# A new order of the second attention's work: key projections in two column pieces, norms and row maxima at other places

### Which function is being tuned?

```python
def _L0_attn_b_ref(X, Wq, bq, Wk, bk, Wv, bv, Wo, bo):
    H = 16                                   # heads of 16 columns
    Q = (X @ Wq.T + bq).reshape(B, S, H, d_head) * scale
    K = (X @ Wk.T + bk).reshape(B, S, H, d_head) * scale
    V = (X @ Wv.T + bv).reshape(B, S, H, d_head)
    scores = jnp.einsum('bqhd,bkhd->bhqk', Q, K)
    scores = jnp.where(causal[None, None], scores, -jnp.inf)
    attn = jax.nn.softmax(scores.astype(jnp.float32), axis=-1)
    out = jnp.einsum('bhqk,bkhd->bqhd', attn, V).reshape(B, S, D)
    return out @ Wo.T + bo

x = x + attn_a(_layernorm(x))
x = x + ffn(_layernorm(x))
x = x + _L0_attn_b_ref(_layernorm(x), ...)
x = x + ffn(_layernorm(x))
```

### What does the change do?

The list is rewritten, and one kind of piece is new. J projects the first two tiles (256 columns) of the late half of the keys into a bank that is then held; K of the late half projects only the other two tiles into the same bank. The norm N and transpose X of the last tiles stand at other places, the late score pairs S are interleaved with the key spreading, seven instead of five late pairs stand before the first T, and later ones, with G and M, have fixed places between the steps. O stands one step earlier.

```diff
@@ -187,38 +187,36 @@
     beside_down = [("K", 0, 0), ("Q", 0, 0), ("V", 0, 0), ("q", 0, 0)] + spread_keys(0, 0)
     beside_down += [("D", 0, 0), ("K", 0, 1), ("Q", 0, 1), ("V", 0, 1), ("N", 0, 4)] + pairs(0, EARLY_MB)
     beside_down += [("D", 0, 1), ("X", 0, 4), ("q", 0, 1)] + spread_keys(0, 1)
-    beside_down += [("N", 0, 5), ("D", 0, 2), ("V", 0, 2), ("X", 0, 5)] + pairs(1, EARLY_MB) + [("N", 0, 6), ("D", 0, 3), ("X", 0, 6)]
-    rest = [("V", 0, 3)] + pairs(2, EARLY_MB) + [("N", 0, 7), ("X", 0, 7), ("Q", 1, 0), ("K", 1, 0)] + pairs(3, EARLY_MB)[:1]
-    rest += [("q", 1, 0), ("Q", 1, 1)] + pairs(3, EARLY_MB)[1:]
+    beside_down += [("N", 0, 5), ("D", 0, 2), ("V", 0, 2), ("X", 0, 5)] + pairs(1, EARLY_MB) + [("N", 0, 6), ("D", 0, 3)]
+    early = pairs(2, EARLY_MB) + pairs(3, EARLY_MB)
     late = [pairs(g, LATE_MB) for g in range(GROUPS_B)]
-    rest += spread_keys(1, 0)[:2] + late[0][:1] + [("q", 1, 1), ("K", 1, 1)] + late[0][1:2] + spread_keys(1, 0)[2:] + late[0][2:]
-    rest += [("G", 0, 0)] + late[1][:1] + [("M", 0, 0)]
-    last = spread_keys(1, 1)
-    extra = {(0, 0): last[:2], (0, 1): [("V", 0, 4), ("V", 0, 5)], (0, 3): [("V", 0, 6), ("V", 0, 7)], (0, 5): last[2:],
-             (1, 4): [("R", 0, 0)], (1, 6): [("R", 0, 1)]}
+    keys = [spread_keys(1, f) for f in range(HALVES)]
+
+    rest = early[:1] + [("X", 0, 6), ("V", 0, 3), ("J", 1, 0), ("N", 0, 7), ("X", 0, 7), ("J", 1, 1)] + early[1:2]
+    rest += [("Q", 1, 0), ("Q", 1, 1), ("K", 1, 0), ("q", 1, 0)] + early[2:3] + [("K", 1, 1), ("q", 1, 1)] + early[3:]
+    rest += late[0][:1] + keys[0][:1] + late[0][1:2] + keys[0][1:2] + late[1][:1] + keys[0][2:3] + late[1][1:2]
+    rest += late[0][2:3] + keys[0][3:] + late[0][3:] + [("G", 0, 0)] + late[1][2:3] + [("M", 0, 0)]
+    after = {(0, 0): keys[1][:1] + late[1][3:], (0, 1): [("V", 0, 4), ("V", 0, 5), ("G", 0, 1)] + late[2][:1],
+             (0, 2): keys[1][1:2], (0, 3): late[2][1:2] + [("V", 0, 6), ("V", 0, 7)], (0, 4): keys[1][2:3] + [("M", 0, 1)],
+             (0, 5): keys[1][3:] + late[2][2:3], (0, 7): late[2][3:],
+             (1, 0): [("G", 0, 2)], (1, 1): late[3][:1], (1, 2): late[3][1:2], (1, 3): [("M", 0, 2)], (1, 4): late[3][2:3],
+             (1, 6): late[3][3:], (1, 7): [("G", 0, 3)],
+             (2, 1): [("M", 0, 3)], (2, 4): [("R", 0, 0)], (2, 6): [("R", 0, 1)]}
     pieces = 2 * J_PAIRS
     for g in range(GROUPS_B):
-        more = (late[g + 1][1:] if g + 1 < GROUPS_B else [])
         for j in range(pieces):
             rest.append(("T", g, j))
-            rest += extra.get((g, j), [])
             before, j2 = divmod(g * pieces + j - 2, pieces)
             if before >= 0 and j2 % 2 == 0:
                 rest.append(("Z", before, j2 // 2))
             before, j2 = divmod(g * pieces + j - 3, pieces)
+            rest += after.get((g, j), [])
             if before >= 0 and j2 % 2 == 0:
                 rest.append(("W", before, j2 // 2))
-            if more and j % 2 == 0:
-                rest.append(more.pop(0))
-                if not more:
-                    rest.append(("G", 0, g + 1))
             if j == 1 and g > 0:
                 rest.append(("C", 0, g - 1))
-            if j == 3 and g > 0:
+            if j == 2 and g > 0:
                 rest.append(("O", 0, g - 1))
-            if j == 7 and g + 1 < GROUPS_B:
-                rest += late[g + 2][:1] if g + 2 < GROUPS_B else []
-                rest.append(("M", 0, g + 1))
     g = GROUPS_B - 1
     rest += [("Z", g, J_PAIRS - 1), ("W", g, J_PAIRS - 1), ("C", 0, g), ("O", 0, g)]
     return beside_down, rest
@@ -235,15 +233,23 @@
 
 def banks_b():
 
-    banks, before, user = {}, {}, {}
+    banks, before, user, held = {}, {}, {}, []
     at, ring = 0, (0, 1)
     for piece in ORDER_B:
-        if piece[0] in "XKQkqVRSMO":
-            n = 2 if piece[0] == "S" else 1
-            banks[piece] = [ring[(at + i) % len(ring)] for i in range(n)]
-            at += n
+        if piece[0] == "K" and piece[1] == 1:
+            banks[piece], before[piece] = banks["J", 1, piece[2]], []
+            user[banks[piece][0]] = piece
+            held.remove(banks[piece][0])
+        elif piece[0] in "XJKQkqVRSMO":
+            banks[piece] = []
+            while len(banks[piece]) < (2 if piece[0] == "S" else 1):
+                if ring[at % len(ring)] not in held:
+                    banks[piece].append(ring[at % len(ring)])
+                at += 1
+            if piece[0] == "J":
+                held += banks[piece]
             before[piece] = [user.get(b) for b in banks[piece]]
-            user.update({b: piece for b in banks[piece]})
+            user.update({b: ("K", 1, piece[2]) if piece[0] == "J" else piece for b in banks[piece]})
         if piece == FIRST_X[-1]:
             at, ring = 2, tuple(range(6))
         if piece == ("M", 0, 0):
@@ -1538,16 +1544,19 @@
                 def project(piece):
 
                     kind, c, f = piece
-                    if kind == "K":
-                        wait(pe, q.xnT_ready, CHUNK * (c + 1))
-                        src, col, n = [xnT_b[c][:, k, :] for k in range(KC)], DIM + f * P, NT
+                    if kind == "Q":
+                        wait(pe, q.own_T_ready, CHUNK * (c + 1))
+                        src, col, cols = [xnT_own[:, k, c * P:(c + 1) * P] for k in range(KC)], f * P, slice(0, P)
                     else:
-                        wait(pe, q.own_T_ready, CHUNK * (c + 1))
-                        src, col, n = [xnT_own[:, k, c * P:(c + 1) * P] for k in range(KC)], f * P, P
+                        tiles = {"J": (0, 2), "K": (2 * c, CHUNK)}[kind]
+                        cols = slice(tiles[0] * P, tiles[1] * P)
+                        wait(pe, q.xnT_ready, CHUNK * c + tiles[1])
+                        src, col = [xnT_b[c][:, k, cols] for k in range(KC)], DIM + f * P
                     for k in range(KC):
-                        last = nc.tensor.matmul(PS[:, BANKS_B[piece][0], 0:n], w_qkv_b[:, k, col:col + P], src[k],
+                        last = nc.tensor.matmul(PS[:, BANKS_B[piece][0], cols], w_qkv_b[:, k, col:col + P], src[k],
                                                 start=(k == 0), stop=(k == KC - 1))
-                    last.then_inc(q.split_in, 1)
+                    if kind != "J":
+                        last.then_inc(q.split_in, 1)
 
                 def picked(kind, i):
                     return pick[:, kind, i, :, :, :].rearrange("p a b d -> p (a b d)")
@@ -1649,13 +1658,13 @@
                 pe.wait_ge(s_in.pick, 1 + 6)
                 for piece in BESIDE_DOWN + PLAN_B:
                     what, a, b = piece
-                    if what in "KQkqVRSMO":
+                    if what in "JKQkqVRSMO":
                         free_banks(pe, piece)
                     if what == "D":
                         down_tile(b)
                     elif what == "X":
                         transpose_tile_b(q, b)
-                    elif what in "KQ":
+                    elif what in "JKQ":
                         project(piece)
                     elif what == "k":
                         keys(a, b)
```

### What did one profiled run look like?

How to read it: one execution, slowest core, us unless ns; L and a number is a source line. 1 busy time by engine, 2 the same in 40 slices (tenths; PEclk the granted TensorE clock), 3 DMA queues, 4 the chain that set the end, 5 groups by cost and what they waited for, 6 DMA issues and landing times.

```text
span 519.7 us, 8697 instructions; the slowest of 8 cores (513.5 to 519.7 us)
## 1 busy us (share of the span) xinstructions
PE 447.2 (86%) x2960; PEld 246.3 (47%) x2984; DVE 347.5 (67%) x1129; ACT 265.2 (51%) x420; POOL 84.0 (16%) x113
## 2 busy tenths in 40 slices
PE   0775769899999999999999999999989796887787
PEld 0441222333333333333332358798868554544487
DVE  2686878999999999999992164643535646765333
ACT  2472415467676767667677753513553134435332
POOL 9400020041412314150403012000000000000000
PEclk9996788999999999999999999989989977978879
DMA  6223100102020201002000000000000000000000
GB/s 185 75 83 119 59 23 0 39 22 60 11 73 2 75 9 56 26 23 59 3 2 3 0 2 1 0 1 0 1 1 1 1 1 0 1 2 1 1 1 21
DMA packets 16603, 13.57 MB, mean 26 GB/s; under 512 B 3888, under 2 KB 15152, under 8 KB 16560
## 3 DMA queue, kind: packets, MB, share of 16 engines
q1 hardware_dynamic: 15248, 12.56, 8.0%
q10 hardware_dynamic: 1312, 0.46, 0.3%
HBM read 10.46 MB, written 2.36 MB: 25 GB/s over the span
## 4 chain that ended last, share of the span: by engine, by line
PE 63%; DVE 17%; issue 8%; ACT 6%; DMA 4%; SPq 0%; ACTq 0%; DVEq 0%
PE PS L1477 16%; PE PS L1384 11%; PE PS L1351 9%; PE PS L1368 8%; DVE mx L982 5%; DVE masked L976 3%; PE PS L1548 2%; DMA w_qkv_a<-in_w_qkv_a 2%; PE PS L1637 2%; PE PS L1392 2%; PE PS L1623 2%; PE PS L1435 1%; PE PS L1593 1%; PE PS L1577 1%; ACT work L714 1%
## 5 line engine op out<-in xcount | busy, mean ns | idle before, releaser
L714 ACT ACTIVATE work<-PS 128x1024 f32<-128x1024 f32 (+1 forms) x192 | 146.9, 811 | 85.0 <-PE PS L1368 83.8
L976 DVE CUSTOM_DVE_ANT_0 masked<-PS,mask_wide 128x128 bf16<-128x128 f32 (+3 forms) x256 | 112.9, 485 | 14.7 <-PE PS L1351 13.1
L1351 PE MATMUL PS<-KT,QT 96*128 96x512 bf16 (+3 forms) x384 | 110.5, 347 | 8.4 <-DVE mx L982 3.5
L1368 PE MATMUL PS<-QT,KT 128*128 128x512 bf16 (+3 forms) x360 | 87.4, 329 | 5.5 <-DMA QT<-mT 2.3
L982 DVE TENSOR_REDUCE mx<-PS 128x1 f32<-128x512 f32 x128 | 83.1, 684 | 8.0 <-PE PS L1351 7.8
L1384 PE MATMUL PS<-work,V 128*32 128x512 f32 (+3 forms) x768 | 82.9, 505 | 0.6 <-POOL work L604 0.3
L604 POOL TENSOR_SCALAR_AFFINE_SELECT work<-work 128x512 f32<-128x512 f32 x64 | 40.9, 638 | 223.2 <-ACT work L714 223.2
L1351 PEld LDWEIGHTS PS<-KT,QT 96*128 96x128 bf16 x384 | 32.1, 99 | 89.9 <-DVE mx L976 39.1
L1368 PEld LDWEIGHTS PS<-QT,KT 128*128 128x128 bf16 x384 | 35.2, 99 | 31.2 <-ACT work L714 7.1
L1075 DVE TENSOR_TENSOR h_sb<-gate_sb,PS 128x512 f32<-128x512 f32 (+1 forms) x24 | 14.3, 598 | 35.4 <-ACT gate_sb L745 35.4
L745 ACT ACTIVATE gate_sb<-PS 128x512 f32<-128x512 f32 (+1 forms) x24 | 12.6, 527 | 48.7 <-PE PS L1477 48.7
(11 more groups left out here) (156 smaller groups left out, 633.0 us busy)
## 6 DMA issues: line engine op xcount, KB each, us to landing
scratch_a<-attn_mem SPq DMA_DIRECT2D x4, 512.0 KB, 3.8
w_piece<-in_w_gate_up SPq DMA_DIRECT2D x8, 256.0 KB, 2.5
QT<-scratch_a SPq DMA_DIRECT2D x16, 96.0 KB
x<-in_x SPq DMA_DIRECT2D x2, 512.0 KB, 9.0
QT<-scratch_a SPq DMA_DIRECT2D x16, 64.0 KB
w_piece<-in_w_down SPq DMA_DIRECT2D x4, 256.0 KB, 2.8
w_qkv_b<-in_w_qkv_b SPq DMA_DIRECT2D x1, 768.0 KB, 7.3
QT<-scratch_a SPq DMA_DIRECT2D x16, 32.0 KB
```

The costliest lines, as they stand in the source:

```text
L714: nc.scalar.activation(PT[:, step % 3, 2 * half:2 * half + 2, off:NT], PS[:, 2 * half:2 * half + 2, off:NT], ACT.Exp, scale=SCALE_A).then_ ...
L976: last = nc.vector.tensor_tensor_reduce(out=masked[:, (len(UNITS) * g + n) % 2, x0 * w:(x0 + 1) * w], in0=PS[:, bank, x0 * w:(x0 + 1) * w] ...
L1351: last = nc.tensor.matmul(dst, QT[0:MAX_ROW, g % 3, i // CHUNK, h, i % CHUNK * P:(i % CHUNK + 1) * P], KT[0:MAX_ROW, g, k0:k0 + w], start= ...
L1368: last = nc.tensor.matmul(PS[:, h, off:NT], KT[:, g, j * P:(j + 1) * P], QT[:, g % 3, c, h, off:NT], start=True, stop=True)
```

### How fast was the old version?

| what | value |
|---|---|
| time, median of 3 runs | 521.52 us (520.89 to 522.63) |
| the profiled execution's own time | 521.75 us |
| its span (slowest core, core 2) | 519.7 us |
| spans of the eight cores | 513.5 to 519.7 us |
| TensorE busy | 447.2 us, 86% |
| VectorE busy | 347.5 us, 67% |
| ScalarE busy | 265.2 us, 51% |
| mean granted clock of the cores | 0.911 to 0.934 |
| last down tile's matmuls end | 408.6 us |
| first step T begins | 435.4 us |
| last output transposes end, second attention | 488 us |

### What was expected?

The prediction took TensorE's waits for VectorE, and its half-speed clock, to hold up the stretch. 521.5 - 3.6 (opening) - 3.4 (steps) = 514.5 us; clock losses that merely move made it 515.0 us, range 510.0 to 519.5.

### Did it help?

Change in run time: -2.8%.

The changed kernel takes 509.85 us (median of 4 runs, 504.25 to 511.46) against 522.08 us (the three executions of the table above and a fourth, 526.43 us): ratio 0.972, interval 0.966 to 0.978, so 12.2 us faster by the medians. Medians are over all executions of a kernel, while the ratios leave out slow ones, here that of 511.46 us, in which one die ran longer at a lower clock. The prediction was 515.0 us with a range of 510.0 to 519.5; the gain is 1.9 times the forecast 6.5 us.

A forecast was written before the change was run, and what follows sets the result against it.

The forecast's parts named there:

- 3.6 us in the opening: Last down tile to first step, 26.76 us before: less waiting, clock and spread maxima, minus two added pairs, gain 3.6 us.
- 3.4 us in the steps: Steps of the attention groups: hidden maximum additions (about 3.6 us) and half a negation, less one added pair, gain 3.4 us net.
- less 0.5 us: Whole stretch: clock losses that merely move raise the expected time from 514.5 to 515.0 us.
- The norm's wait of 3.0 us: Opening: TensorE's wait before the last normalised tile nearly goes, as the norm moves ahead by two maxima; about 2.3 us gained.
- Two more score pairs in front of the first step: Opening: two pairs of the next group's scores cost 2 x 1.29 = 2.6 us of VectorE time.
- The 1.9 us put down for the clock: Opening: clock 0.86 means about 7.5 us at half speed, 3.7 us lost; less idle time gives back half, 1.9 us.
- the 2 us for maxima spread earlier: Opening: maxima spread earlier among the projections save about 2 us more.
- the first column piece would fill TensorE's wait: Opening: the first column piece of a key projection fills the rest of the norm's wait, within the 2.3 us gain.
- moved work only fills gaps elsewhere, so I count 3.4 us net: Steps: work moved between groups brings no gain of its own, leaving 3.4 us net.
- The waits for additions: Steps: of 4.8 us in four maximum additions to the queries, early transposes hide three, about 3.6 us.
- The negation: Counted in the steps: TensorE's wait of 2.2 us for one negation, perhaps half of it gained.
- The strongest way to the other side: Opening and steps: a 2.6 us later first step and new TensorE stalls outweigh the gains, ending at 523.5 us; slower 0.07.

### Why was the prediction right about the direction and too small?

The change made the kernel 12.2 us faster (522.08 to 509.85 us, ratio 0.972, 0.966 to 0.978); 6.5 us were forecast, 3.6 us in the opening (from the last down tile of the feed-forward to the first step of scores) and 3.4 us in the steps, less 0.5 us. The time lay just outside the range of 510.0 to 519.5 us.

**Main cause.** The new order lets VectorE deliver what TensorE needs before TensorE asks for it, in the opening and even more at the group ends, and with these waits went most of TensorE's time at its lower level (1.2 GHz). Between the last down tile and the second feed-forward the profile shows 73.9 us where it was 90.1 us (medians of eight cores), and time at the lower level fell from 43.1 to 8.3 us. Neither waits nor clock alone carries it:

- With the old order kept and spare matmuls put where TensorE stood idle, the time at the lower level fell to 11.2 us and the kernel took 516.86 against 521.91 us, while the stretch got 3.1 us shorter. The clock alone thus gave back 3 to 5 us, net of the time that the spare matmuls took.
- At the upper level throughout, the second group still took 12.3 us in the old order, with spare matmuls and without, and 8.4 us in the new. That is 3.9 us of order in one group.
- With the changed kernel's transposes of the maxima set back to the ends of the groups (one score pair and one negation moved with them by a step), the stretch took 80.6 us: 2.4 us more where the waits were, and 4.2 us more in the last group and the output projection, whose order was the same and whose clock fell to 0.64.
- With the new opening alone the stretch got 3.4 us shorter, with the new steps alone 6.3 us, with both 16.2 us. The time at the lower level changed by +2.1, -14.2 and -34.8 us: only both together took most of it away.

**The opening (forecast 3.6 us gained): about right.** It fell from 26.3 to 23.5 us, 2.8 us. Two of its terms were measured by themselves and held. The norm's wait of 3.0 us shrank to 0.4 us (2.3 us forecast). Two more score pairs in front of the first step cost the forecast 2.6 us: with five pairs the new opening took 20.9 us, with seven 23.5 us. The 1.9 us put down for the clock and the 2 us for maxima spread earlier were not measured apart. That the first column piece would fill TensorE's wait was true, but not where it paid: with the late keys projected whole that wait was 1.3 us and the opening 23.8 us, only 0.3 us longer, since its end goes at VectorE's pace. Yet the kernel then took 512.74 us, and 7 of 32 cores had a mean clock of 0.952 or more, against 25 of 32. A core of that kernel that kept its clock took 74.05 us for the stretch, one that did not 81.36 us. So a small difference in the opening was priced in the stages behind it, and the forecast had no term for that.

**The steps (forecast 3.4 us net): here the prediction failed.** The step that failed was "moved work only fills gaps elsewhere, so I count 3.4 us net". The steps and the output projection became 13.4 us shorter (63.8 to 50.4 us, the stretch less the opening), of which 2.7 us came in the fourth group and 2.0 us in the projection, for which nothing was forecast. Two things were mis-sized.

First the order. I counted the waits for the additions and a negation, but not those for the causal mask (3.2 us in all before, 0.9 us after), nor what moving 1.3 us of own-row matmuls into the third group, which had lost three score pairs, would free. The waits for additions that I did count fell from 4.8 to 1.0 us, as forecast; yet setting them back alone cost 2.4 us at equal clock, less than the 3.6 us I had put down. The negation I misread: its wait of 2.2 us lay at the end of the opening and not in the steps, and it stayed (2.0 us), with one of 0.7 us new in the third group, where I had put down half as gained. In the second group, of 3.9 us gained at equal clock, 0.7 us are thus the late transposes; the trace of the old order shows 1.2 us of waits for the mask and 1.3 us of own-row matmuls beside it, but these two were not tried apart.

Second the clock. I credited 1.9 us for it in the opening and nothing in the steps, reading 0.77 and 0.84 in the second and third group as something that would merely move. I also read it from one core: core 2 had 27.8 us of time at the lower level (low time) in this stretch, other cores up to 54.8 us. The trace before did allow a price: its fourth group took 7.1 us on core 2 at a clock of 1.00 and 9.5 us on core 4 at 0.50, 0.26 us for each us of low time. With the new opening alone the second group took 12.3 us on a core at 1.00 and 16.1 us on one at 0.54, again 0.26; with the late keys projected whole, two cores differed over the stretch by 0.39 us per us. By 0.26 to 0.39, the 34.8 us less of low time in the profiled execution are worth 9 to 14 us of its 16.2 us; this is an estimate, and it is above the 3 to 5 us that the spare matmuls gave back, as they also took time themselves (the third group grew from 12.3 to 13.5 us).

A second estimate goes by stage, from cores that ran a stage of the old order at or near the upper level. The second group took 12.3 us there (median 14.1 us), the fourth 7.1 us (median 9.5 us), the third 10.9 us with 3.5 us of low time, so some 10.0 us without (median 12.3 us); the changed kernel has 8.4, 6.8 and 8.4 us. That gives the order 3.9, 0.3 and 1.6 us, about 6 us, and the clock the rest of these groups and the 2.0 us of the projection, about 8 us. The exact split stays open: attempts to hold the clock with spare matmuls also shifted the steps, and with the late maxima they only moved the fall elsewhere.

The Trainium skill's page "TensorE: Matmul & The Clock Gate", section "HAM oscillation — how this bites in real kernels", takes the penalty as throttled time x (1 - 1.2/2.4), which is half. These runs show less, 0.26 and 0.39 us per us, and here the measurement decides; in the second group part of the slower work fell into time in which TensorE had waited anyway (busy 5.0 us more, group 3.8 us longer). The same page of the Trainium skill, section "A second HAM failure mode: psum-queue depth-cycling", describes a kernel in which TensorE idles so often for a moment between groups of matmuls that its clock swings between the two levels. The traces agree: waits of at most 0.9 us at three group ends, set back alone, raised the low time from 8.3 to 22.1 us.

**Why the kernel gained 12.2 us and the profiled stretch 16.2 us.** The time is that of the slowest of eight cores. Over all cores and executions the median span did fall by as much, 16.3 us (516.8 to 500.5 us). In the profiled execution no core fell in the middle groups. In another execution of the changed kernel, two cores at a clock of 0.936 spanned 509.4 and 507.8 us, the others 498.4 to 501.4 us; in which stage they fell is not known, as that execution has no trace. A typical core is faster by more than the kernel, and the slowest one is still a matter of luck.

**The strongest way to the other side** (two added pairs, the ring of three banks, an output transpose directly behind its copy and half clock in the denser steps, together 523.5 us) did not come. Its parts showed only as small terms: the output transpose set directly after its copy waits 1.6 us in all (0.6 us before), and the first group, with its additional pair, kept its 16.8 us.

### What carries over to other kernels?

Where two engines hand work to and fro, put the preparation of the next group between the steps of this one, and look at what stands in each engine's queue ahead of the awaited instruction. When a stage shows a granted clock well below 1.00 and short waits, price the waits twice, once as time and once as clock, look for the second price in later stages too, and read the clock of all cores before the change, because the slowest one sets the time. Where the clock takes part, do not add up parts that were tried alone: here 3.4 and 6.3 us alone were 16.2 us together. Filling waits with spare matmuls held the clock in one kernel; where 1.4 us of them stood in waits of 0.8 and 0.9 us, the stretch got 1.2 us longer and the fall only moved.

### What did the runs show of the hardware?

- The same instructions on two cores of one execution took 12.3 and 16.1 us, by the granted clock of 1.00 and 0.54 alone.
- A wait's price can fall later than the wait: with waits of 0.9, 0.8 and 0.3 us set back at the group ends, the second and third group kept a clock of 1.00 on six cores, and the last group, unchanged, fell to 0.64 and took 9.3 us for 6.8 us. The same last group also fell to 0.64 with the new steps behind the old opening, where no wait stood at these group ends.
- Matmuls whose result nobody reads made a kernel 5.0 us faster by the medians (ratio 0.992, 0.989 to 0.995), with the order and all other work as before.
- Almost the same order can have a very different spread: with the late keys projected whole, the low time of the eight cores was 9.0 to 27.8 us, in the changed kernel's profile 8.2 to 8.6 us, and over all executions 7 and 25 of 32 cores had a mean clock of 0.952 or more.
